# Attention scores from two 4-byte parts on 64-row matmul tiles, with three shared PSUM banks

**Profile.** The page is one execution under the profiler, slowest core; times in us unless marked ns, Lnnn a source line. Parts: engine busy times, 40 slices in busy tenths (PEclk is TensorE's granted clock), DMA queues, the critical chain, the costliest instruction groups (busy, mean ns, idle before and its releaser), DMA issues. The chain is left out here.

```text
span 1932.2 us, 30187 instructions
## 1 busy us (share of the span) xinstructions
PE 1847.7 (96%) x10294; PEld 675.3 (35%) x10294; DVE 1345.7 (70%) x1396; ACT 1252.0 (65%) x2313; POOL 532.9 (28%) x739
## 2 busy tenths in 40 slices
PE   4679999999999999999999999999999999999996
PEld 3323322334323343334423343234423343234425
DVE  5666778776687667776687667786687766786605
ACT  4215677776677756776677666776576766776582
POOL 6325322113302431114402331014402232014403
PEclk8859999999999999999999999999999999999998
DMA  6831010201001010200101010100102010010000
GB/s 159 137 55 39 12 37 1 37 1 27 11 1 37 1 31 7 37 1 12 26 1 36 1 31 7 29 8 7 31 1 36 2 31 7 10 28 1 7 17 12
DMA packets 48598, 46.98 MB, mean 24 GB/s; under 512 B 5363, under 2 KB 48131, under 8 KB 48448
## 3 DMA queue, kind: packets, MB, share of 16 engines
q1 hardware_dynamic: 48448, 45.05, 11.7%
HBM read 30.83 MB, written 13.63 MB: 23 GB/s over the span
## 5 line engine op out<-in xcount | busy, mean ns | idle before, releaser
L711 DVE TENSOR_REDUCE maxes<-wide 128x1 f32<-128x1024 f32 x992 | 1168.5, 1220 | 407.0 <-PE wide L400 406.9
L949 ACT ACTIVATE ring<-bank 128x512 f32<-128x512 f32 x2006 | 1089.0, 596 | 449.2 <-PE bank L427 449.2
L427 PE MATMUL bank<-queries,keys 99*128 99x512 bf16 x2006 | 691.6, 386 | 3.3 <-ACT ring L949 2.2
L400 PE MATMUL wide<-keys,queries 96*128 96x512 bf16 x2048 | 619.9, 385 | 28.4 <-DVE slice_maxes L706 8.0
L439 PE MATMUL bank<-ring,values 128*17 128x512 f32 x4096 | 540.4, 599 | 0.7 <-ACT ring L949 0.6
L427 PEld LDWEIGHTS bank<-queries,keys 99*128 99x128 bf16 x2006 | 153.2, 96 | 771.7 <-ACT ring L949 656.5
L400 PEld LDWEIGHTS wide<-keys,queries 96*128 96x128 bf16 x2048 | 199.6, 98 | 234.1 <-issue 55.6
L1214 POOL TENSOR_TENSOR relu<-relu 128x512 f32<-128x512 f32 x56 | 58.2, 1039 | 344.5 <-ACT relu L1000 344.5
L1145 POOL TENSOR_SCALAR mparts<-maxs 128x16 bf16<-128x16 f32 x32 | 8.3, 260 | 395.7 <-DVE maxs L719 381.9
L528 PE MATMUL bank<-attn_all,w 128*128 128x256 f32 x480 | 114.0, 381 | 0.0
L439 PEld LDWEIGHTS bank<-ring,values 128*17 128x17 f32 x4096 | 67.8, 95 | 128.0 <-issue 105.8
(11 more groups left out here) (151 smaller groups left out, 905.0 us busy)
## 6 DMA issues: line engine op xcount, KB each, us to landing
queries<-q_parts SPq DMA_DIRECT2D x96, 128.0 KB, 4.3
keys<-k_parts SPq DMA_DIRECT2D x48, 128.0 KB, 4.5
q_parts<-part SPq DMA_DIRECT2D x48, 128.0 KB, 1.7
x<-x SPq DMA_DIRECT2D x8, 512.0 KB, 6.5
out<-x SPq DMA_DIRECT2D x16, 256.0 KB, 2.2
ring<-x SPq DMA_DIRECT2D x2, 1024.0 KB, 7.1
queries<-mrows SPq DMA_DIRECT2D x128, 3.0 KB
k_parts<-part SPq DMA_DIRECT2D x12, 128.0 KB, 4.4
```

Of the source, the lines that this page charges most:

```text
L400: ins = e.matmul(bank[:, j * BANK:(j + 1) * BANK], queries[0:SPLIT, b % SLOTS, g, q * P:(q + 1) * P], keys[0:SPLIT, b % NG * G + g, key_at ...
L427: e.matmul(banks[i], keys[0:ROWS, head, kt * P:(kt + 1) * P], queries[0:ROWS, b % SLOTS, g, :]).then_inc(s_score, 1)
L711: e.tensor_reduce(maxes[:, b % 2, q, g, at:at + 1], bank[:, :], AX_X, ALU.max) \
L949: e.activation(probs[n % RING], banks[score_bank[n]], ACT.Exp).then_inc(s_exp, 1)
```

**Old kernel.**

- median of 3 runs: 1931.92 us
- profiled execution: its own time, its span: 1934.19 us, 1932.2 us
- TensorE (PE) matmul busy: 1847.7 us, 96%
- TensorE weight load (PEld) busy: 675.3 us, 35%
- VectorE (DVE) busy: 1345.7 us, 70%
- ScalarE (ACT) busy: 1252.0 us, 65%
- GpSimd (POOL) busy: 532.9 us, 28%
- mean granted TensorE clock: 0.979 of full speed

**Reference program.**

```python
x = x + attn(layernorm(x)); x = x + ffn(layernorm(x))
# attn:
q = x @ q_w.T + q_b                                        # 4096 x 256
xd = conv1d(x, conv_w, stride=2, pad=1, per channel) + conv_b   # 2048 x 256
k, v = xd @ k_w.T + k_b, xd @ v_w.T + v_b
att = softmax(einsum('bhnd,bhmd->bhnm', q, k) / sqrt(16))  # 16 heads, 4096 x 2048
out = einsum('bhnm,bhmd->bhnd', att, v) @ out_w.T + out_b
# ffn: w = ternary(w_latent) * row scale
h = x @ w_fc.T + gate * (x @ v.T @ fast_b.T @ u.T)         # 4096 x 1024
y = max(h, 0)**2 @ w_proj.T
```

**Change tried.** Queries and keys are held as two parts of 4 bytes (type float32r, part 0 is the rounded value, part 1 the remainder) instead of three of bf16, and three products of parts make up a score: 48 rows, 50 with the maximum and its remainder. Two heads share a column of the buffers, one in rows 0 to 49 and one in rows 64 to 113, and their matmuls use 64-row tiles of the array. Both score tiles of a row pair are issued one behind the other, then the matmuls for the maxima, whose two banks now hold the two heads of a pair over the same 512 keys. The scores and all other stages share three banks, each use taking the one that was lent longest ago, while the last block also gets four more. Splitting takes one rounding copy and one subtraction instead of two copies and two subtractions (the maxima are split the same way), and the last product of the feed-forward part is cut into two segments.

```diff
-Q_PART = (0, 0, 0, 1, 1, 2)
-K_PART = (0, 1, 2, 0, 1, 0)
-MINUS_ONES = struct.unpack("<f", struct.pack("<I", 0xBF80BF80))[0]
+Q_PART = (0, 0, 1)
+K_PART = (0, 1, 0)
+HALVES = 2
...
+    def __init__(self, banks):
+        self.banks = list(banks)
+        self.kept = set()
         self.at = {}
+        self.before = {}
         self.count = {}
-
-    def lend(self, bank, key):
+        self.newest = {}
+
+    def lend(self, key, keep=False):
+        bank = min((i for i in self.banks if i not in self.kept),
+                   key=lambda i: (self.age(i), self.banks.index(i)))
         k = self.count.get(bank, 0)
-        self.count[bank] = k + 1
+        if key[0] != "s":
+            self.count[bank] = k + 1
         self.at[key] = (bank, k)
+        self.before[key] = self.newest.get(bank, (None, None))[0]
+        self.newest[bank] = (key, len(self.at))
+        if keep:
+            self.kept.add(bank)
+
+    def release(self, key):
+        bank = self.at[key][0]
+        self.kept.discard(bank)
+        self.newest[bank] = (key, len(self.at))
+
+    def age(self, bank):
+        return self.newest.get(bank, (None, 0))[1]
...
-        keys = sb("keys", [ROWS, H, NK], BF16)
-        queries = sb("queries", [ROWS, SLOTS, G, CH], BF16)
+        keys = sb("keys", [P, HP, NK], F32R)
+        queries = sb("queries", [P, SLOTS, GP, CH], F32R)
+        keys_raw, queries_raw = keys[:, :, :].bitcast(F32), queries[:, :, :, :].bitcast(F32)
...
-        k_parts = nc.dram_tensor("k_parts", [PARTS, C, NK], BF16).ap()
-        q_parts = nc.dram_tensor("q_parts", [2, PARTS, P, CH], BF16).ap()
+        k_parts = nc.dram_tensor("k_parts", [HALVES, C, NK], F32).ap()
+        q_parts = nc.dram_tensor("q_parts", [2, HALVES, P, CH], F32).ap()
...
+        UNITS = [(0, q, gp, s) for s in range(NSC) for q in range(QT) for gp in range(GP)]
+        UNITS += [(b, q, gp, s) for b in range(1, NB) for q in range(QT) for gp in range(GP) for s in range(NSC)]
+        BLOCK_UNITS = QT * GP * NSC
+        PER_STEP = BLOCK_UNITS // KT
+        before_loop = BLOCK_UNITS + 3 * PER_STEP
         goal = [before_loop]
         for step in range(STEPS):
-            goal.append(min(MATMULS, PER_STEP * (step + 1 + KT + LEAD), before_loop +
-                            -(-(2 * PER_STEP * KT - before_loop) * (step + 1) // (KT - LEAD))))
+            goal.append(min(len(UNITS), PER_STEP * (step + 1 + KT + LEAD), before_loop +
+                            -(-(2 * BLOCK_UNITS - before_loop) * (step + 1) // (KT - LEAD))))
             goal[-1] = max(goal[-1], goal[-2])
         for i in (0, 1):
             for key in weight_uses(i):
-                table.lend(3, key)
-        table.lend(3, ("place", 0))
+                table.lend(key)
+        table.lend(("place", 0))
         for b in range(NB):
+            if b == NB - 1:
+                table.banks.extend(LATE_BANKS)
             for kt in range(KT):
+                for g in range(G):
+                    table.lend(("s", (b * KT + kt) * G + g))
                 if kt == KT - LEAD + 1 and b + 1 < NB:
-                    table.lend(3, ("place", b + 1))
+                    table.lend(("place", b + 1))
                 if kt == 1 and b % 2 == 0 and b + 2 < NB:
-                    table.lend(3, ("q", b // 2 + 1))
+                    table.lend(("q", b // 2 + 1))
                 if kt == 2 and b > 0:
-                    table.lend(3, ("div", b - 1))
+                    table.lend(("div", b - 1))
                 for c, i in segments.get((b, kt), ()):
                     for key in (tail_uses(c, i) if c >= 0 else weight_uses(i)):
-                        table.lend(3, key)
-
...
                 i, k = USE[key]
-                if k:
-                    e.wait_ge(s_emptied[i], k)
+                old = table.before[key]
+                if old is None:
+                    if i in LATE_BANKS:
+                        e.wait_ge(s_max, len(UNITS))
+                elif old[0] == "s":
+                    e.wait_ge(s_exp, old[1] + 1)
+                else:
+                    e.wait_ge(s_emptied[i], USE[old][1] + 1)
                 return i, banks[i]
...
                 for u in range(first, end):
                     n, j = divmod(u, 2)
-                    b, q, g, at = UNITS[n]
+                    b, q, gp, at = UNITS[n]
+                    half = 1 - j
                     bank = wide[n % 2]
-                    if b == 0:
-                        g, key_at = g + j, at * SK
-                    else:
-                        key_at = at * (NK // 2) + j * BANK
                     if j == 0:
                         e.wait_ge(s_qin[b // 2 % 2], 6 * 16 * (b // 4 + 1))
                         if b == 0:
                             e.wait_ge(s_kin[at], 12 * 16)
                         if n >= 2:
                             e.wait_ge(s_max, n - 1)
-                    ins = e.matmul(bank[:, j * BANK:(j + 1) * BANK], queries[0:SPLIT, b % SLOTS, g, q * P:(q + 1) * P],
-                                   keys[0:SPLIT, b % NG * G + g, key_at:key_at + BANK])
+                    rows = slice(ROW_TILE * half, ROW_TILE * half + SPLIT)
+                    ins = e.matmul(bank[:, half * BANK:(half + 1) * BANK],
+                                   queries[rows, b % SLOTS, gp, q * P:(q + 1) * P],
+                                   keys[rows, b % NG * GP + gp, at * SK:(at + 1) * SK])
                     if j:
                         ins.then_inc(s_unit, 1)
                 return end
             def place_max(b):
                 i, bank = lend(("place", b))
-                turned = bank[:, 0:BANK // 2].bitcast(BF16)
-                e.wait_ge(s_mparts, 5 * (b + 1))
-                e.wait_ge(s_ident, 2)
+                e.wait_ge(s_mparts, 2 * (b + 1))
                 for q in range(QT):
-                    ins = e.transpose(turned[:, q * P:(q + 1) * P], mparts[:, q, :], identb[:, :])
+                    ins = e.transpose(bank[:, q * P:(q + 1) * P], mparts[:, q, :], ident[:, :])
                 ins.then_inc(s_filled[i], 1)
             def score_tile(b, kt, g):
-                n, head = (b * KT + kt) * G + g, b % NG * G + g
+                n = (b * KT + kt) * G + g
                 if kt == 0 and g == 0:
                     e.wait_ge(s_mrows, G * 16 * (b + 1))
-                    e.wait_ge(s_minus, 16)
-                i = score_bank[n]
-                if tile_before[n] is not None:
-                    e.wait_ge(s_exp, tile_before[n] + 1)
-                elif i in PROLOGUE_BANKS:
-                    e.wait_ge(s_emptied[i], PROLOGUE_USES[i])
-                else:
-                    e.wait_ge(s_max, len(UNITS))
-                e.matmul(banks[i], keys[0:ROWS, head, kt * P:(kt + 1) * P],
-                         queries[0:ROWS, b % SLOTS, g, :]).then_inc(s_score, 1)
+                    e.wait_ge(s_minus, 32)
+                _, bank = lend(("s", n))
+                rows = slice(ROW_TILE * (g % 2), ROW_TILE * (g % 2) + ROWS)
+                e.matmul(bank, keys[rows, b % NG * GP + g // 2, kt * P:(kt + 1) * P],
+                         queries[rows, b % SLOTS, g // 2, :]).then_inc(s_score, 1)
...
-                score_tile(b, kt, 0)
-                score_tile(b, kt, 1)
-                middle = min(goal[step] + 3, goal[step + 1])
-                max_scores(goal[step], middle)
-                score_tile(b, kt, 2)
-                max_scores(middle, goal[step + 1])
-                score_tile(b, kt, 3)
+                at, end = 2 * goal[step], 2 * goal[step + 1]
+                for gp in range(GP):
+                    score_tile(b, kt, 2 * gp)
+                    score_tile(b, kt, 2 * gp + 1)
+                    at = max_scores(at, min(at + 2, end) if gp < GP - 1 else end)
...
-
-                for n in range(first // 2, end // 2):
-                    b, q, g, at = UNITS[n]
-                    bank = wide[n % 2]
+                for n in range(first, end):
+                    b, q, gp, at = UNITS[n]
                     e.wait_ge(s_unit, n + 1)
-                    if b == 0:
-                        e.tensor_reduce(slice_maxes[:, q, g:g + 2, at], bank[:, :].rearrange("p (j n) -> p j n", j=2),
-                                        AX_X, ALU.max).then_inc(s_max, 1)
-                    else:
-                        if b > 2:
-                            e.wait_ge(s_combined, b - 1)
-                        e.tensor_reduce(maxes[:, b % 2, q, g, at:at + 1], bank[:, :], AX_X, ALU.max) \
-                            .then_inc(s_max, 1)
-                return end
+                    if b > 1:
+                        e.wait_ge(s_combined, b - 1)
+                    e.tensor_reduce(maxes[:, b % 2, q, 2 * gp:2 * gp + 2, at],
+                                    wide[n % 2][:, :].rearrange("p (j n) -> p j n", j=2), AX_X, ALU.max) \
+                        .then_inc(s_max, 1)
...
-                done = 4 * n
+                whole, parts = split_full[which], split_parts[which]
```

(155 more changed lines are left out.)

91 lines of the change are left out of this document (33 added, 58 removed).

**Estimate beforehand.** The prediction took TensorE's throughput to bound the loop: halving the score-type matmul slots saves 425 us and leaves 1507 us; plus 60 us for weight loads and 50 us for waits, about 1620 us, range 1510 to 1820.

**After the run.** The kernel now needs 1.9% more time.

The changed kernel takes 1968.21 us (median of 4 runs, 1967.04 to 1969.13) against 1931.94 us before (4 runs on the same chip, 1930.77 to 1933.16): a ratio of 1.0187, 95% interval 1.017 to 1.0205. It is 36 us slower, where 312 us of gain were forecast.

The account below looks back on a forecast made before the run.

Parts of the forecast that it names:

- TensorE is busy 699.60 of 700 us, so it sets the time.: Middle stretch of the loop: TensorE sets the time, against VectorE busy 509.13 us and ScalarE 481.26 us.
- The forecast took 425 us: Loop of 512 steps: eight score-type matmul slots become four, saving 0.83 us a step, which leaves 1507 us.
- Eight score-type matmuls in 1.66 us, and some 0.8 us of a step is other work.: One 3.41 us loop step: eight matmuls of 207 ns, V products in 0.98 us, the rest other stages' work, which stays.
- If 4-byte parts stream at one column a cycle, two fit side by side.: Score-type matmuls: at 48 to 50 rows a score, two heads' matmuls share the array's halves, so eight slots become four.
- several passes: 4-byte matmuls: four passes add 1.66 us a step, about 2780 us; two only give the gain back; slower 0.13.
- 0.1 to 0.2 us of a step to waits: Loop step: three engines nearly level and shared banks tying scores to other work cause waits; 50 us in the sum.
- 30 ns a pair: Weight loads of 4-byte operands on TensorE: longer loading costs this much per pair of matmuls, 60 us in all.

**Why the prediction was wrong.**

**The main cause.** The loop was not bound by TensorE's throughput, neither before nor after, but by a chain through the PSUM banks of the scores: the products with V end, the first score tiles are written, ScalarE's exponentials free a bank, the fourth tile is written, the products with V follow. The change lets two of TensorE's score-type matmuls (score tiles and maxima) run at once, and the chain stays: with three banks for four score tiles a step, the plain step, one without another stage, went from 2.87 to 2.83 us. The number that shows it: in the changed kernel with half of the maximum matmuls left out, two more shared banks and nothing else took 384 of the 512 steps (those of blocks 4 to 27, from the starts of the products with V) from 1358.8 to 1140.3 us and the plain step to a median of 2.13 us (1697.7 us in all). With all the maximum matmuls no bank is free for this, so the full kernel with five banks was not run.

**"TensorE is busy 699.60 of 700 us, so it sets the time."** This is the step that failed. Busy is the union of latencies, and matmuls that overlap or are spread out fill the time without being needed. In the kernel before, the five matmuls between the second and the fourth score tile filled the wait for two exponentials almost exactly; with a quarter of the score-type matmuls left out there, the kernel took 1925.45 us, the same 384 steps 1323.1 instead of 1322.8 us. The forecast took 425 us, the time of 2048 such matmuls, out of the loop. The run left out half as many (1024 of 0.217 us, 222 us), and they were slack, not path.

**"Eight score-type matmuls in 1.66 us, and some 0.8 us of a step is other work."** The stretch that the prediction read, from 999.68 us, began inside a step and held seven. A step without other work is 2.87 us (the products with V start at 1001.34 and 1004.21), so other work was 3.41 - 2.87 = 0.54 us on average. A whole step, read together with ScalarE, would also have shown the fourth tile starting 0.06 us after the second exponential ended.

**"If 4-byte parts stream at one column a cycle, two fit side by side."** This held: two 512-column matmuls of 4 bytes on 64-row tiles take 0.23 us, where one bf16 matmul had taken 0.22. The rival by which the time was to end on the other side, several passes, was wrong too: the kernel is slower, but not for that.

**"0.1 to 0.2 us of a step to waits", and "30 ns a pair" for the loads.** Both sizes were wrong. The fourth tile starts 0.61 us behind its partner, because it waits for a bank. Nor did the sum have a term for order: the two matmuls of the maxima that now stand behind the waiting tile make up, by the traces, about 0.22 us of a step. The 4-byte operands cost 0.24 us a plain step (2.83 against 2.59 us with 2-byte parts), because they stand in the chain twice: a weight load of 184 instead of 96 ns lengthens both the way to the first exponential (0.53 against 0.42 us) and the way from the fourth tile to the products with V (0.66 against 0.54 us). With 2-byte parts the changed kernel took 1826.61 us (86.4 us less in the 384 steps, and 26.4 us less up to the first products with V, where also less is stored), so the type alone turns a gain of 5.5% into a loss. The Trainium skill (TensorE: Matmul & The Clock Gate, "Weight-path perf modes") states that the fast weight load is on for 128 weights unless the type is FP32. It does not say how float32r counts; the load times here, 184 ns against 96 ns for bf16 and 189 ns for fp32, all for 128 columns, would fit float32r counting as FP32.

**Why slower, and not merely the same.** Over the 384 steps (1322.8 us before, 1358.4 after), the 192 plain ones gained 8 us and the others lost 44. Of that, 25.4 us come from cutting the last product of the feed-forward part in two: its bank is held over four steps, the scores have two left, and each such step takes about 0.5 us more; with the product whole the kernel took 1946.01 us. The rest is about 0.1 to 0.3 us in most steps with another stage: even with the product whole, the 156 intervals with another stage are 22.5 us longer than before the change, and the 228 without are 12.3 us shorter. The four fp32 matmuls (eight instructions) of a widening segment, the first product of the feed-forward part, took 1.82 us up to the products with V before and 1.92 us after, and the maxima are now turned as fp32, in 0.59 instead of 0.32 us. The former is not the 4-byte type: with 2-byte parts it is 1.92 us too. The rest of the reason is argued from the traces only: before, score tiles and segments both used all 128 rows, and now a segment follows matmuls on 64-row tiles. The Trainium skill (TensorEngine Tiling (Array Packing), "Key Properties") states that a change of tiling mode drains the engine, which would fit; no run here isolated it.

**What to carry to other kernels.**

A matmul engine that is 96% busy may still wait in a chain: follow one period of the loop from a buffer's release to the next, and leave some work out to see whether the period moves, before counting on a saving. By these traces, though no run tested it, matmuls that do not need the awaited buffer belong in front of the one that does. Making tiles on 64 rows and running them in pairs paid here only where a pair's banks were free at the same time; count the banks a step needs against how soon the consumer frees them. Latency of a wider type (load and first result) counts in full where the engine restarts after a wait, even when its streaming rate is unchanged.

**What the runs showed of the hardware.**

Float32r operands streamed 512 columns in 0.23 us, hardly slower than bf16 (0.22), and in pairs on two 64-row tiles, but their 128-column weight load took 184 ns against 96 ns and the mean latency of a score tile was 473 against 385 ns. The Trainium skill (TensorEngine Tiling (Array Packing), "PSUM Bottleneck") states that tiling speeds up TensorE but not the emptying of PSUM; here a bank was emptied every 0.54 us before and every 0.52 us after (2.17 / 4 and 2.06 / 4), and with three banks for four score tiles a step this decided.

The granted clock at the start differed between the kernels. In the window from 100 to 300 us the granted share was 0.87 in the changed kernel and 0.55 with half of the maximum matmuls left out (576 matmul instructions in the window against 930), so the second ran mostly at the lower of the two levels, 1.2 GHz; it needed 258.8 us for its first 64 steps instead of 210.0. No run isolated what kept the clock down.
